# State reads of a chunked recurrence turned around, gates grouped, and three idle matmuls added

## What was changed

The state reads swap their operands: the 32 columns of keys and queries are the weights and the state moves (128 columns), so that the result lies transposed; it is copied to SBUF (`act_read`, `dve_read`) and turned back by 16 transposes (`pe_turn_read`). KQ is laid out anew for it, and beta is loaded to a tile of its own. All four gate tiles of a chunk stand in its first slot, which has seven tiles; the other two slots have three (or two). Three matmuls of 512 columns, whose result is not used, stand ahead of the fourth turn. The `end` factors have one buffer in place of two and are computed at the end of GpSimd's chunk. ScalarE's `act_block_diag` comes after the first sub-block.

```diff
-    SLOT = ((("a", 0, GATE), ("q", 0, RAW), ("k", 0, CONV), ("k", 1, CONV)),
-            (("a", 1, GATE), ("q", 1, RAW), ("k", 2, CONV), ("k", 3, CONV)),
-            (("a", 2, GATE), ("v", 0, RAW), ("q", 2, CONV), ("q", 3, CONV)),
...
+    SLOT = ((("a", 0, GATE, 0), ("a", 1, GATE, 1), ("a", 2, GATE, 0), ("a", 3, GATE, 1),
+             ("q", 0, RAW, 0), ("k", 0, CONV, 1), ("k", 1, CONV, 0)),
+            (("q", 1, RAW, 0), ("k", 2, CONV, 1), ("k", 3, CONV, 0)),
+            (("v", 0, RAW, 0), ("q", 2, CONV, 1), ("q", 3, CONV, 0)),
+            (("a", 4, GATE, 0), ("a", 5, GATE, 1), ("a", 6, GATE, 0), ("a", 7, GATE, 1),
+             ("v", 5, RAW, 0), ("v", 1, CONV, 1), ("v", 2, CONV, 0)),
+            (("v", 3, CONV, 0), ("v", 4, CONV, 1)),
+            (("v", 6, CONV, 0), ("v", 7, CONV, 1)))
...
-        def pe_state_read(pe, at, r, b4):
+        def pe_state_read(pe, at, r):
...
+            pe.transpose(R_PS[r][0][:, 0:P], id_sb[:, :], id_sb[:, :])
             for i in range(4):
-                c = 16 * r + 4 * i + b4
-                for hh in range(2):
-                    rows = slice(64 * hh, 64 * hh + 64)
-                    mm = pe.matmul(XS_PS[r][hh][:, (c % 16) * 32:(c % 16) * 32 + 32], S[rows, c, :],
-                                   KQ[rows, nxt.par, :, c, nxt.t0:nxt.t0 + CT], start=True, stop=True)
+                for b4 in range(4):
+                    c = 16 * r + 4 * i + b4
+                    for hh in range(2):
+                        rows = slice(64 * hh, 64 * hh + 64)
+                        mm = pe.matmul(R_PS[r][hh][32 * b4:32 * b4 + 32, i * P:(i + 1) * P],
+                                       KQ[rows, nxt.par, c, nxt.m, :, :].rearrange("p k t -> p (k t)"), S[rows, c, :],
+                                       start=True, stop=True)
+            mm.then_inc(read_done, 1)
+
+        def pe_turn_read(pe, at, r):
+            pe.wait_ge(read_act, at.n(3, r + 2))
+            if r == 1:
+                pe.wait_ge(read_dve, at.n(1, 1))
+            for hh in range(2):
+                for i in range(4):
+                    mm = pe.transpose(XS_PS[r][hh][:, i * P:(i + 1) * P], reads[:, hh, i * P:(i + 1) * P], id_sb[:, :])
+            mm.then_inc(xs_done, 1)
...
+        def pe_fill(pe, count):
+            for i in range(count):
+                pe.matmul(T_PS[0][:, :], id_sb[:, :], w_q[:, 0, :], start=True, stop=True)
...
             pe_spread(pe, at, (2, 3))
+            pe_fill(pe, 3)
             pe_turn_w(pe, at, 3)
...
             pe_update(pe, at, (2, 3))
-            pe_state_read(pe, at, 0, 0)
-            pe_state_read(pe, at, 0, 1)
+            pe_state_read(pe, at, 0)
             pe_update(pe, at, (4, 5, 6, 7))
-            pe_state_read(pe, at, 0, 2)
-            pe_state_read(pe, at, 0, 3)
-            for b4 in range(4):
-                pe_state_read(pe, at, 1, b4)
+            pe_turn_read(pe, at, 0)
+            pe_state_read(pe, at, 1)
+            pe_turn_read(pe, at, 1)
...
+        def act_read(act, at, r):
+            act.wait_ge(read_done, at.n(2, r + 1))
+            act.wait_ge(xs_done, at.n(2, r + 2))
+            for hh in range(2 - r):
+                nc.scalar.activation(reads[:, hh, :], R_PS[r][hh], ACT.Copy).then_inc(read_act, 1)
...
-            act_block_diag(act, own, at)
             act_project(act, nwin, slot)
             act_coef(act, at, 2)
             act_w(act, at, 0)
             act_out(act, at, 0)
+            act_block_diag(act, own, at)
...
-            for f in range(6):
+            for f in range(4):
                 act_state(act, at, f)
+            act_read(act, at, 0)
+            for f in (4, 5):
+                act_state(act, at, f)
+            act_read(act, at, 1)
```

More of the change, by code:

```diff
@@ L243, in recurrence @@
     RAW, CONV, GATE = "raw", "conv", "gate"
-    SLOT = ((("a", 0, GATE), ("q", 0, RAW), ("k", 0, CONV), ("k", 1, CONV)),
-            (("a", 1, GATE), ("q", 1, RAW), ("k", 2, CONV), ("k", 3, CONV)),
-            (("a", 2, GATE), ("v", 0, RAW), ("q", 2, CONV), ("q", 3, CONV)),
-            (("a", 3, GATE), ("v", 5, RAW), ("v", 1, CONV), ("v", 2, CONV)),
-            (("a", 4, GATE), ("a", 5, GATE), ("v", 3, CONV), ("v", 4, CONV)),
-            (("a", 6, GATE), ("a", 7, GATE), ("v", 6, CONV), ("v", 7, CONV)))
+    SLOT = ((("a", 0, GATE, 0), ("a", 1, GATE, 1), ("a", 2, GATE, 0), ("a", 3, GATE, 1),
[6 more added lines that the diff above has]
+            (("v", 6, CONV, 0), ("v", 7, CONV, 1)))
     TILES = [tile for slot in SLOT for tile in slot]
+    SLOT_AT = [sum(len(slot) for slot in SLOT[:n]) for n in range(len(SLOT) + 1)]
     CONV_GROUPS = ((("k", 0), ("k", 1)), (("k", 2), ("k", 3)), (("q", 2), ("q", 3)), (("q", 0), ("q", 1), ("v", 0)),
@@ L283, in recurrence @@
         Kw = sb("K", [P, 2, NC_, WT])
-        KQ = sb("KQ", [P, 2, 2, NC_, WT])
+        KQ = sb("KQ", [P, 2, NC_, MCH, 2, CT])
+        btk = sb("btk", [P, NC_, WT])
         Vw, Aw = (sb(n, [P, 2, 2, NC_, WT]) for n in ("V", "A"))
@@ L294, in recurrence @@
         a12 = sb("a12", [P, 2, N_, NSUB])
-        end = sb("end", [P, 2, N_, NSUB, ST])
+        end = sb("end", [P, N_, NSUB, ST])
         S = sb("S", [P, NC_, DV])
@@ L313, in recurrence @@
         S_PS = (P_PS[0][:, :], P_PS[1][:, :], G_PS[:, 0, :], G_PS[:, 1, :], flat(0), T_PS[0][:, :], T_PS[1][:, :], flat(1))
+        reads = coef[:, 2:4, :, :, :].rearrange("p j n k x -> p (j n k x)")[:, 0:1024].rearrange("p (h n) -> p h n", h=2)
+        R_PS = ((G_PS[:, 0, :], G_PS[:, 1, :]), (T_PS[0][:, :], T_PS[1][:, :]))
         XS_PS = ((P_PS[0][:, :], P_PS[1][:, :]), (G_PS[:, 0, :], G_PS[:, 1, :]))
@@ L323, in recurrence @@
                              "c_copied", "o_copied", "s_act", "halo_done"))
-        dt_copied = sem("dt_copied")
+        end_ready, dt_copied, read_done, read_act, read_dve = (sem(n) for n in ("end_ready", "dt_copied", "read_done", "read_act", "read_dve"))
         prod_ready, kb_ready, v_ready, cross_ready, dec_ready, c_ready, w_decayed, v_added = (sem(n) for n in (
@@ L390, in _ @@
                 pool.memset(dec_e[:, :, :, :], 0.0)
-                pool.memset(end[:, :, :, :, :], 1.0).then_inc(zeroed, 1)
+                pool.memset(end[:, :, :, :], 1.0).then_inc(zeroed, 1)
                 init((pool, prod_ready, 4), (pool, kb_ready, 1), (pool, v_ready, 1), (pool, cross_ready, 1),
-                     (pool, dec_ready, 1), (pool, c_ready, 4), (pool, w_decayed, 3), (pool, v_added, 3))
+                     (pool, dec_ready, 1), (pool, end_ready, 1), (pool, c_ready, 4), (pool, w_decayed, 3), (pool, v_added, 3))
             @block.vector
@@ L398, in _ @@
                 dve.memset(xn_w[:, 0, :, :, 0:HALO], 0.0).then_inc(zeroed, 1)
[L399 removed]
+                init((dve, w_ready, 4), (dve, xs_used, 2), (dve, s_dve, 2),  (dve, s_faded, 8), (dve, conv_done, NCONV))
             @block.scalar
@@ L409, in _ @@
                 init((pe, proj_done, NT), (pe, gq_done, 4), (pe, turned_w, 8), (pe, x_done, 3), (pe, upd_done, 3),
-                     (pe, xs_done, 2), (pe, spread_done, 3), (pe, gram_done, 1), (pe, kt_done, 2))
+                     (pe, xs_done, 2),  (pe, spread_done, 3), (pe, gram_done, 1), (pe, kt_done, 2))
         def pe_project(pe, at, slot):
             par = at.par
-            for i in range(4 * slot, 4 * slot + 4):
-                kind, n, mode = TILES[i]
+            for i in range(SLOT_AT[slot], SLOT_AT[slot + 1]):
+                kind, n, mode, bank = TILES[i]
                 w_sb = {"q": w_q, "k": w_k, "v": w_v, "a": w_a}[kind]
@@ L419, in pe_project @@
                     pe.wait_ge(halo_done, at.w(1, 1))
-                if i >= 2 and TILES[i - 2][2] == CONV:
-                    pe.wait_ge(conv_done, at.w(NCONV, CONV_OF[i - 2] + 1))
+                same = [o for o in range(i) if TILES[o][3] == bank]
+                if not same:
+                    pe.wait_ge(conv_done, at.w(NCONV, NCONV, back=1))
+                elif TILES[same[-1]][2] == CONV:
+                    pe.wait_ge(conv_done, at.w(NCONV, CONV_OF[same[-1]] + 1))
                 else:
-                    pe.wait_ge(proj_used, at.w(NT, i - 1))
+                    pe.wait_ge(proj_used, at.w(NT, same[-1] + 1))
                 lo, hi = {"q": (0, TH - 1), "k": (1, TH), "v": (1, TH), "a": (HALO, TH)}[kind]
                 for k in range(KC):
-                    mm = pe.matmul(P_PS[i % 2][:, 0:B * (hi - lo)], w_sb[:, k, n * P:(n + 1) * P], xn_w[:, par, k, :, lo:hi],
+                    mm = pe.matmul(P_PS[bank][:, 0:B * (hi - lo)], w_sb[:, k, n * P:(n + 1) * P], xn_w[:, par, k, :, lo:hi],
                                    start=(k == 0), stop=(k == KC - 1))
@@ L443, in pe_turn_w @@
                 if j == 0 and half == 0:
-                    pe.wait_ge(s_act, at.n(6, 6, back=1))
+                    pe.wait_ge(read_act, at.n(3, 3, back=1))
                 elif j == 0:
-                    pe.wait_ge(s_dve, at.n(2, 1, back=1))
+                    pe.wait_ge(read_dve, at.n(1, 1, back=1))
```

(71 more changed lines are left out.)

15 lines of the change are left out of this document (6 added, 9 removed).

## The computation

```python
q = silu(conv(x @ Wq.T)); k = silu(conv(x @ Wk.T)); v = silu(conv(x @ Wv.T))
a = sigmoid(x @ Wa.T + ba); beta = sigmoid(x @ Wb.T + bb)
def step(S, ins):                       # S: (b, h, 64, 128)
    q_t, k_t, v_t, a_t, b_t = ins
    read = einsum('bhk,bhkv->bhv', k_t, S)
    err = read - v_t
    S = a_t[:, :, None, :] * S - b_t[:, :, None, None] * k_t[..., None] * err[:, :, None, :]
    o_t = einsum('bhk,bhkv->bhv', q_t, S)
    return S, o_t
```

## The kernel as it stood

| what | value |
|---|---|
| median of three runs | 4394.43 us (4394.09 to 4396.65) |
| the profiled execution's own time | 4392.73 us |
| span of that execution in the trace | 4390.9 us |
| TensorE matmul busy | 3690.7 us, 84% |
| VectorE, ScalarE, GpSimd busy | 56%, 44%, 40% |
| granted TensorE clock, whole span | 0.852 |
| chunks of the recurrence | 32 |
| ScalarE copy of a 128x512 bank (L651) | 596 ns mean |
| ScalarE table load, 1000 to 1110 us | 12 loads, 1283 ns mean |

### One profiled run, no edit

One profiled execution on the slowest core, in us unless ns is written; L12 is line 12 of the kernel. 1 busy time (PEld: TensorE's weight loads), 2 busy tenths in 40 slices (PEclk: granted clock), 3 DMA queues, 4 the chain that ended last, 5 costly groups with the idle time before them and its releaser, 6 DMA issues. The chain is left out here.

```text
span 4390.9 us, 71805 instructions
## 1 busy us (share of the span) xinstructions
PE 3690.7 (84%) x24772; PEld 2616.0 (60%) x24772; DVE 2446.1 (56%) x4626; ACT 1940.7 (44%) x3961; POOL 1734.9 (40%) x1911
## 2 busy tenths in 40 slices
PE   4888888888888888888899689798987797878887
PEld 2777777777777777777788354545453543435353
DVE  4566666666665666665555655545452636454362
ACT  4555555455555555554444343434341524334241
POOL 1556555565555565555122422323230504132140
PEclk8777877778877788777899889899998898988988
DMA  4001000000000000000322301010002000000000
GB/s 153 18 28 28 28 28 26 4 28 28 28 28 28 28 28 28 28 15 23 134 97 98 94 1 20 1 20 1 10 1 72 11 1 30 1 30 1 20 1 15
DMA packets 127494, 138.14 MB, mean 31 GB/s; under 512 B 76929, under 2 KB 106769, under 8 KB 120593
## 3 DMA queue, kind: packets, MB, share of 16 engines
q1 hardware_dynamic: 127120, 133.29, 10.0%
HBM read 92.10 MB, written 41.17 MB: 30 GB/s over the span
## 5 line engine op out<-in xcount | busy, mean ns | idle before, releaser
L1523 PE MATMUL f_mm<-f_wqkv,f_X 128*128 128x512 f32 x768 | 361.9, 617 | 95.0 <-ACT f_qk_all L1742 46.0
L1626 PE MATMUL f_mm<-f_cen,f_w 128*128 128x512 f32 x768 | 351.5, 618 | 30.8 <-ACT f_cen L1807 21.5
L1891 POOL TENSOR_TENSOR f_PR<-f_PR,f_rinv 128x1024 f32<-128x1024 f32 (+1 forms) x128 | 214.9, 1679 | 307.1 <-DVE f_rinv L1977 305.9
L858 DVE SCALAR_TENSOR_TENSOR r_conv<-r_p,r_cw,r_conv 128x256 f32<-128x256 f32 x612 | 286.1, 481 | 56.1 <-ACT r_conv L625 41.4
L1523 PEld LDWEIGHTS f_mm<-f_wqkv,f_X 128*128 128x128 f32 x768 | 142.4, 196 | 282.1 <-issue 186.6
L1626 PEld LDWEIGHTS f_mm<-f_cen,f_w 128*128 128x128 f32 x768 | 150.7, 198 | 234.7 <-issue 199.6
L1784 ACT ACTIVATE f_PR<-f_sim,f_nmax 128x256 f32<-128x256 f32 (+1 forms) x512 | 221.8, 445 | 145.3 <-DVE f_nmax L1959 128.4
L768 POOL TENSOR_TENSOR r_XO<-r_XO,r_V 128x256 f32<-128x256 f32 x96 | 66.8, 723 | 550.3 <-DVE r_XO L869 550.3
L1867 POOL TENSOR_TENSOR f_qk_all<-f_qk_all,f_sqr_rot 128x1024 f32<-128x1024 f32 x64 | 150.2, 2348 | 335.2 <-DVE f_sqr_rot L1933 335.2
L453 PE MATMUL r_t<-r_id,r_W 128*128 128x128 f32 x1024 | 156.4, 301 | 120.8 <-POOL r_W L774 79.3
L1882 POOL TENSOR_TENSOR f_X<-f_x_next,f_X 128x1024 f32<-128x1024 f32 x16 | 30.3, 1895 | 541.1 <-SPq L1684 309.1
(11 more groups left out here) (217 smaller groups left out, 9277.7 us busy)
## 6 DMA issues: line engine op xcount, KB each, us to landing
g_o_in<-o_d SPq DMA_DIRECT2D x18, 1024.0 KB, 5.9
r_bt<-beta_d SPq DMA_DIRECT2D x17, 1024.0 KB, 6.5
o_d<-r_V SPq DMA_DIRECT2D x16, 1024.0 KB, 4.5
r_KQ<-betak_d SPq DMA_DIRECT2D x34, 256.0 KB, 5.1
r_xn_w<-xn_d SPq DMA_DIRECT2D x18, 256.0 KB, 5.8
g_xn_in<-xn_d SPq DMA_DIRECT2D x18, 256.0 KB, 2.8
x_d<-g_x SPq DMA_DIRECT2D x17, 256.0 KB, 3.5
xf_d<-g_xf SPq DMA_DIRECT2D x17, 256.0 KB, 2.1
```

Source lines behind the costliest of these rows:

```text
L858: ins = dve.scalar_tensor_tensor(out=conv[:, s, :, :], in0=src[:, :, tap:tap + WT], scalar=c_w[:, cc, tap:tap + 1], in1=conv[:, s, :, :], ...
L1523: m = pe.matmul(b.ps[:, :], X[:, u, k, off:off + P], w_qkv[:, k, kind * INNER:(kind + 1) * INNER], start=(k == 0), stop=(k == KC - 1))
L1626: m = pe.matmul(b.ps[:, :], w_1[:, k, col:col + P], cen[:, u, k, :], start=(k == 0), stop=(k == KC - 1))
L1891: pool.tensor_tensor(pr, pr, ri, ALU.mult).then_inc(s["scaled"], 1)
```

## A guess before measuring

The prediction took TensorE, busy at clock 0.50 through each chunk's end, as the bound. 6.5 us from the end plus 1 us from the gates, over 32 chunks, made 240 us: 4155 us, range 4040 to 4280.

## On the chip

Run time went down by 3.1%.

The changed kernel takes 4258.14 us (median of four runs, 4251.56 to 4267.56) against 4395.54 us before: a ratio of 0.9688, 95% interval 0.9669 to 0.9707. That is 137 us less. It lies in the predicted range of 4040 to 4280, 103 us above the likeliest case of 4155. The span of the profiled execution went from 4390.9 to 4256.7 us, and the end of the last state read from 2080.6 to 1950.5: 130 of the 134 us lie in the recurrence.

A forecast was written before the change was run, and what follows sets the result against it.

The forecast's parts named there:

- the likeliest case: Whole kernel: 7.5 us saved in each of 32 chunks, 240 us, giving 4155 us; faster was given 0.92.
- TensorE is busy for nearly all of it and at 0.50: Chunk's end: 22.4 us from fourth turn to last state read, TensorE full, reads at granted clock 0.50.
- the end would get 4 us shorter at 0.50 and 9 at full clock: Chunk's end: saving of 9 us if the added matmuls keep the clock up, 4 us if it stays at 0.50.
- a middle of 6.5: Chunk's end: saving taken as 6.5 us, between 4 us at clock 0.50 and 9 us at full clock.
- 14.2 less 6, less 3 to 4 for copies and waits, plus 2.5: Chunk's end: old reads 14.2 us, new work 6, copies and waits 3 to 4, faster updates and spreads 2.5.
- So 6 us of TensorE at full clock stand for 14.2: State reads at chunk's end: new reads and transposes need 6 us at 1.00, against 14.2 us for 128 old records.
- The upper estimate of 3 us for a half: New state reads, 128 columns moved: at most 3 us per half, 1.5 with the two row halves side by side.
- 1 us a chunk for the gates: Gate tiles gathered in the first slot: delayed first turn and earlier later turns together gain 1 us a chunk.
- The first slot was to cost 2.5 us more: First slot: three more tiles, some 3.3 us, of which about 2.5 us delay the first turn.
- The later turns were to gain 1.5 to 2 us each: Later slots: without gate tiles and the 0.85 us table-load wait, their turns come 1.5 to 2 us earlier each.
- outlast the idle time there by 0.8 us: Ahead of the fourth turn: the added matmuls run about 0.8 us longer than the 1.78 us gap they fill.
- The rival: Chunk's end: clock stays 0.50, new reads hardly overlap, fills and first slot cost 3 us a chunk; 4490 us, slower 0.06.

## Afterwards

### Why the prediction was right in its range and wrong in its sum

**The main cause.** The kernel got faster because the end of each chunk, from the fourth turn to the last state read, got shorter: 22.71 to 14.14 us a chunk, 274 us over the 32 chunks, with its time at a granted clock of 0.50 down from 22.0 to 2.3 us. Of the 274 us, 148 went back in the first slot and 73 ahead of the fourth turn, and 77 were gained at the second and third turns. Two of the edits shorten the end, and each does most of it without the other. With the three unused matmuls left out of the changed kernel the end still fell to 17.19 us, 12.1 of them at 0.50, and the time to 4274 us; so 122 of the 137 us are there without them. Put alone into the kernel before, the unused matmuls took the end to 17.25 us and the time from 4393 to 4234, and with six of them in odd chunks to 14.06 us and 4139.5, with the old reads. The unused matmuls fill TensorE's idle time ahead of the fourth turn. What they are worth depends on the rest: 159 us in the kernel before, 61 us beside the turned reads with gates four to a slot (4305 to 4243), 15 us in the changed kernel, where they shorten the end by 3.05 us and cost 2.63 ahead of it.

**What bounds the end of a chunk.** The prediction said that TensorE is busy for nearly all of it and at 0.50. This held. It also said that the end would get 4 us shorter at 0.50 and 9 at full clock. With the turned reads but no unused matmuls and no regrouped gates it got 5.2 shorter; with the whole change 8.6. The prediction took a middle of 6.5, since it didn't decide whether the clock would hold; the term is 2.1 us a chunk too small. The 9 is not the sum of the terms given for it: 14.2 less 6, less 3 to 4 for copies and waits, plus 2.5 makes 7 to 8, and no terms are given for the 4. That 9 lies near the measured 8.6 is in part luck.

**"So 6 us of TensorE at full clock stand for 14.2" mixed two causes.** This step set new reads at 1.00 against old reads at 0.50 and put the whole difference down to the swap. At 1.00 the old reads take about 8 us (32 records in 1.98 us, four times), not 14.2. The new ones with their 16 transposes take 4.5 us (1.16 twice, 1.09, 1.06), but their result has to be copied out and waited for. At or near 1.00 both give much the same end: 13.4 to 13.7 us in even chunks with old reads, 13.9 to 14.7 with turned ones (13.1 in the odd chunks of the fastest such kernel). The turned reads are worth something where the old ones would run at 0.50: 17.5 us against 22.7 without the unused matmuls, and 13.1 against 20.8 in odd chunks with three of them.

**The size of the turned reads.** The upper estimate of 3 us for a half, or 1.5 if the two row halves go side by side, was too high: 64 records take 1.16 us at 1.00. The Trainium skill ("TensorE: Matmul & The Clock Gate", Part 3) says that matmuls on separate tiles of the array run concurrently. The trace agrees: 64 records in 1.16 us are 18 ns each, where a single record of them is 269 ns long.

**The cost that wasn't seen: the start of the next chunk.** The prediction counted no price of the turned reads outside the end. The trace after shows one: VectorE has convolutions left to do when the reads are done, and TensorE waits some 3 us for it to free the banks; the first slot is 2.1 us longer (9.21 against 7.12 us with the turned reads but neither the regrouped gates nor the unused matmuls).

**The gates: forecast a gain of 1 us a chunk, measured a loss.** The prediction added 1 us a chunk for the gates to 6.5 for the end and had 7.5. Measured were 8.57 for the end, less 4.63 for the first slot and 2.29 ahead of the fourth turn, plus 2.40 at the second and third turns: 4.05. So the side that was to give 1 us took 4.5, and the gain is 137 us where 240 were forecast. The range was wide enough to hold it. The first slot was to cost 2.5 us more: this is right (11.75 against 9.26 with the gates put back), and with the 2.1 us of the reads it makes 4.6. The later turns were to gain 1.5 to 2 us each: they gained 1.4 and 1.0. What was missed is, besides the reads' 2.1 us, the stretch before the fourth turn. The added matmuls were to outlast the idle time there by 0.8 us, a figure from an even chunk, where TensorE was idle for 1.78 us; in the odd chunks of before it was idle for 4.9 to 5.0. The stretch is 2.3 us longer on average and 3.8 in odd chunks, where only two tiles are left in each of the later slots. There TensorE waits up to 2.35 us for VectorE at the turns, its clock falls to 0.50 for 13.7 of 15.5 us, and the added matmuls take 4.45 us in place of 2.84. With the gates put back the same stretch takes 9.5 us and has no low clock.

**A side effect hidden by the grouping.** The change also moved the block-diagonal copy on ScalarE behind the first sub-block. With gates four to a slot this makes TensorE wait 1.92 us in place of 0.85 and costs 89 us (4243 against 4154 us). With the gates grouped, the second turn doesn't show this cost (9.22 us after the first); that kernel wasn't run with the copy put back. So putting the gates back alone gained only 15 us, while putting back the gates and the copy gained 104.

**The rival** (the clock stays at 0.50 and the new reads hardly overlap, 4490 us) didn't come about, in either half.

What stays open: the turned reads without the moved copy, the one-buffer `end` factors and the new layout were not run, so the reads' own price at 4305 us is not separated from the copy's, which an estimate puts at 48 us there (the first to the second turn took 12.08 us in place of 10.59, times 32). How much of the 2.1 us in the first slot comes back if VectorE's last convolutions are put elsewhere wasn't tried. Six unused matmuls in odd chunks were not run with the turned reads. Nor was the grouping of the gates on the kernel before; its price is read from the kernels with turned reads and added matmuls, where the moved block-diagonal copy works against it.

### What to carry to other kernels

Where a stretch runs at half the granted clock with TensorE full, price a change of its matmuls at both clocks, and price filling the idle time ahead of it by itself: here one line of unused matmuls in waits that were there anyway took the kernel to 4234 us, and the whole rewrite to 4258. Look at every kind of chunk before sizing such a line: the idle time was 1.8 us in even chunks and 4.9 in odd ones. Moving work between slots so that each wait ends sooner also empties the later slots, and the emptier TensorE lost its clock here for 13.7 us ahead of each odd fourth turn; count the idle time that a regrouping opens, not only the work that it moves. When several edits go in together, run each alone, since one may hide the price of another.

### What the runs showed of the hardware

- TensorE ran at 0.50 although it was fully busy. In the kernel before, over the later old reads (64x128 weights, 32 columns moved); the columns are the stretch, its length, the busy time of TensorE matmul, weight load, VectorE, ScalarE and GpSimd, the granted clock, and DMA:

```profile
1039.50:1049.40 9.90, 9.90 (x94) 9.89 (x94) 5.12 (x12) 4.36 (x8) 0.00 (x0) 0.50 0.01 2
```

The clock rose only after the projections of 256 and 280 columns had begun. Even where these reads started at 1.00 it fell under them: with six added matmuls in odd chunks the clock fell within the old reads in 27 of 32 chunks, 10.8 to 12.6 us after the turn, and TensorE was busy for all of the 4 us before each fall. The Trainium skill ("TensorE: Matmul & The Clock Gate", Part 1) says that the gate goes by how busy the engine has recently been. The two levels agree with that page; here an engine without idle time stayed at or fell to the lower one, and the measurement decides.
- With the operands swapped (64x32 weights, 128 columns moved), on the same data, the clock rose again within the turned reads' transposes: with gates four to a slot and no added matmuls this was 12.7 to 14.1 us after the turn, in all 32 chunks. Which of the two, reads or transposes, raised it wasn't told apart.
- With three added matmuls alone TensorE stood idle for 2.15 to 2.25 us ahead of each odd turn, and in 11 of 16 odd chunks the clock fell by 2.3 us after the turn and stayed low for the rest of the end. With that time filled by three more it stayed at 1.00 for 11 to 12 us after the turn in 12 of them; in four it fell at 6.5 to 6.7 us, with TensorE busy for all of the 4 us before.
- Gathering the gates cut ScalarE's table loads in the recurrence from 191 to 64, of 1283 ns each. That is 163 us of ScalarE's time, and little of it was on the path: the second and third turns came earlier by 77 us in all, shorter slots included.
